# Expert blocks taken in turn from two halves of the block list, and a shared expert that starts before the routing is done

**Profiler page.** The page is one execution under the profiler, slowest core; times in us unless marked ns, Lnnn a source line. Parts: engine busy times, 40 slices in busy tenths (PEclk is TensorE's granted clock), DMA queues, the critical chain, the costliest instruction groups (busy, mean ns, idle before and its releaser), DMA issues.

```text
span 3169.7 us, 35780 instructions; the slowest of 8 cores (3085.3 to 3169.7 us)
## 1 busy us (share of the span) xinstructions
PE 2188.3 (69%) x11570; PEld 1089.7 (34%) x11570; DVE 1113.2 (35%) x1946; ACT 843.1 (27%) x1285; POOL 576.1 (18%) x777
## 2 busy tenths in 40 slices
PE   2575887777709999577677668043858769585787
PEld 2353555454504444233333334011313223122343
DVE  0043444444403222132233224134644544223666
ACT  0132333333201111021112112001224456393222
POOL 1221222211100100122222212122221121000122
PEclk9797888887759999798888889576978889798899
DMA  8827998895192222768776871722031120602111
GB/s 150 157 48 93 134 133 114 120 121 80 47 165 82 98 107 100 255 191 279 266 236 218 274 248 54 166 81 87 21 114 47 48 93 1 133 1 101 53 54 53
DMA packets 100884, 382.03 MB, mean 121 GB/s; under 512 B 32370, under 2 KB 49522, under 8 KB 88178
## 3 DMA queue, kind: packets, MB, share of 16 engines
q0 software_dynamic: 34000, 237.04, 34.7%
q1 hardware_dynamic: 66706, 142.72, 14.6%
HBM read 575.56 MB, written 131.33 MB: 223 GB/s over the span
## 4 chain that ended last, share of the span: by engine, by line
PE 48%; DMA 20%; DVE 11%; issue 7%; ACT 4%; another core or an unknown queue 4%; POOL 3%; SPq 1%; POOLq 1%; DVEq 0%; ACTq 0%
DMA m_bias<-b,m_bidx 8%; PE psm L1162 6%; PE psm L555 4%; DMA a_yb<-ys,slot 4%; PE psx L1162 4%; PE psm L1131 3%; PE psm L1123 3%; PE psx L1143 3%; PE psx L1636 3%; DMA d_xf<-xin 3%; PE psr L1598 3%; PE psm L679 2%; PE psm L1621 2%; DMA x<-a_ya 2%
## 5 line engine op out<-in xcount | busy, mean ns | idle before, releaser
L1674 ACT ACTIVATE a_p<-psm,a_negb 128x1024 bf16<-128x1024 f32 (+1 forms) x320 | 299.9, 986 | 286.4 <-PE psm L1621 284.0
L1162 PE MATMUL psm<-m_w,m_xT 128*128 128x512 bf16 x1248 | 277.9, 380 | 6.2 <-DMA m_w<-w3b,m_widx 4.8
L1636 PE MATMUL psx<-a_p,a_v 128*65 128x512 bf16 (+3 forms) x640 | 185.9, 374 | 97.5 <-DVE a_p L1759 52.6
L1162 PE MATMUL psx<-m_w,m_hT 128*128 128x512 bf16 x624 | 157.8, 411 | 36.5 <-ACT m_hT L1229 36.5
L1162 PEld LDWEIGHTS psm<-m_w,m_xT 128*128 128x128 bf16 x1248 | 121.9, 98 | 155.8 <-issue 10.7
L1225 ACT ACTIVATE m_h<-m_hb 128x512 bf16<-128x512 f32 x78 | 48.6, 630 | 441.9 <-DVE m_hb L1338 440.5
L1338 DVE TENSOR_TENSOR m_hb<-psm,m_bias 128x512 f32<-128x512 f32 x78 | 52.5, 689 | 237.3 <-DMA m_bias<-b,m_bidx 206.8
L1621 PE MATMUL psm<-a_qt,a_kt 64*128 64x512 bf16 (+3 forms) x640 | 120.3, 371 | 20.6 <-ACT a_p L1674 17.7
L782 ACT CAST d_PT<-psm 128x512 bf16<-128x512 f32 x96 | 57.0, 594 | 270.4 <-PE psm L589 270.4
L1131 PE MATMUL psm<-xb,m_w 128*128 128x512 bf16 x512 | 123.2, 384 | 4.8 <-DVE m_zh L1313 4.8
L1143 PE MATMUL psx<-m_w,m_zh 128*128 128x512 bf16 x512 | 113.2, 383 | 16.8 <-DVE m_xz L1327 12.5
(11 more groups left out here) (264 smaller groups left out, 3976.3 us busy)
## 6 DMA issues: line engine op xcount, KB each, us to landing
ys<-m_yt SPq DMA_DIRECT2D x39, 512.0 KB
w1b<-w1T POOLq DMA_DIRECT2D x8, 2048.0 KB, 29.8
w3b<-w3T POOLq DMA_DIRECT2D x8, 2048.0 KB, 30.4
w2b<-w2T POOLq DMA_DIRECT2D x8, 2048.0 KB, 30.1
xs<-c_zero SPq DMA_DIRECT2D x39, 256.0 KB, 23.0
m_xg<-xs SPq DMA_DIRECT2D x39, 256.0 KB
d_xf<-xin SPq DMA_DIRECT2D x16, 512.0 KB, 5.4
d_xtk<-xtok SPq DMA_DIRECT2D x16, 512.0 KB, 4.6
```

The costliest lines, as they stand in the source:

```text
L1162: i = t.matmul(bank[half][:], xT[:, d, :], w[:, d * D + half * 512:d * D + half * 512 + 512], start=d == 0, stop=d == ND - 1)
L1636: i = t.matmul(k.psx[hi][0:65, c0:512], q.V65[kb][:, h * 65:h * 65 + 65], q.P[s % 4][:, hi, c0:512], start=kb == 0, stop=kb == 4 * qc + 3)
L1674: i = s.activation(q.P[n % 4][:, :, c0:512], k.sp[n % 2][:, :, c0:512], AF.Exp, bias=q.negb[qc % 2][:, hp:hp + 1], scale=0.125)
```

**Starting point.**

- Profiled execution: 3171.41 us
- Span of its slowest core: 3169.7 us (the cores: 3085.3 to 3169.7)
- TensorE matmul busy: 2188.3 us (69%)
- VectorE busy: 1113.2 us (35%)
- ScalarE busy: 843.1 us (27%)
- GpSimd busy: 576.1 us (18%)
- Granted TensorE clock, mean: 0.842
- Moved by the core's DMA queues: 382.03 MB, mean 121 GB/s
- Chain that ended last: PE 48%, DMA 20% (bias gathers 8%), DVE 11%, issue 7%

**Reference program.**

```python
def _L0_ffn_ref(x, gate_w, w1, b1, w2, b2, w3, b3, sw1, sw2, sw3):
    xt = x.reshape(-1, D)                                  # D = H = 1024, E = 8, K = 2, I = 2048
    scores = jax.nn.softmax(xt @ gate_w.T, axis=-1)
    top_vals, idx = jax.lax.top_k(scores, K)
    xs = xt[:, None, :] * top_vals[:, :, None]
    y = jnp.zeros_like(xt)
    for e in range(E):
        mask = (idx == e)
        h = jax.nn.silu(jnp.einsum('tkd,hd->tkh', xs, w1[e]) + b1[e])
        x2 = jnp.einsum('tkh,dh->tkd', h, w2[e]) + b2[e]
        x3 = jnp.einsum('tkd,hd->tkh', xs, w3[e]) + b3[e]
        y = y + jnp.sum(x2 * x3 * mask[:, :, None], axis=1)
    z = jax.nn.silu(xt @ sw1.T) * (xt @ sw2.T) @ sw3.T
    return y + z

x = layernorm(x + L0_attn(x))      # delta rule, 4 heads of 256
x = layernorm(x + L0_ffn(x))
x = layernorm(x + L1_attn(x))      # causal softmax attention, 16 heads of 64
x = layernorm(x + L1_ffn(x))
```

**Patch.** The blocks are taken alternately from the first and the second half of the list, so that each weight buffer serves one half, and a gather is skipped when the block before it in the list has the same expert. Three of the six shared matrices are loaded during the first stage, into the projection buffers that are free by then, and the other three after the small constants. The routing becomes a generator whose pieces run between the shared expert's products. The scatters take place every third pair of products from the ninth on, the loads and stores of the shared expert's outputs are put in another order, and the bias gather goes ahead of the gather of w2.

```diff
+HALF = (NB + 1) // 2
...
+        if i == 12:
+            c.sig("l0_q_full").wait_ge(g, 3, 7)
+            load_shared(c, k, g, "sw1T", 0)
+        if i == NT - 2:
+            c.sig("l0_k_full").wait_ge(g, NT - 1, 1)
+            load_shared(c, k, g, "sw2T", 0)
+            c.sig("l0_v_full").wait_ge(g, NT - 1, 1)
+            load_shared(c, k, g, "sw1T", 1)
...
+def block(b):
+
+    return b // 2 if b % 2 == 0 else HALF + b // 2
+
+
 def scatter_tile(g, n):
 
-    return g * 4 + n // 4 if n % 4 == 2 else None
+    t, off = divmod(g * 16 + n - 8, 3)
+    return t if off == 0 and 0 <= t < NT else None
...
+    for t in range(2):
+        load_xa(t)
+        load_xz(t)
+    for g, n in shared_order():
+        t = scatter_tile(g, n)
+        if t is not None and t + 2 < NT:
+            load_xa(t + 2)
+        if n == 15:
+            for t in range(4 * g, 4 * g + 4):
+                store_z(c, k, y, t)
+                if 1 <= t < NT - 1:
+                    load_xz(t + 1)
...
+def load_shared(c, k, g, nm, ih):
+    m = k.m
+    buf = {"sw1T": (m.w1[0], m.w3[0]), "sw2T": (m.w1[1], m.w3[1]), "sw3T": (m.w2[0], m.w2[1])}[nm][ih]
+    c.sig(f"ld_{nm}{ih}").then_inc(g.dma_start(out=buf[:], in_=c.inp[nm][ih * 128:(ih + 1) * 128, :]), 0, by=16)
...
-    for n, (buf, nm, ih) in enumerate(((m.w1[0], "sw1T", 0), (m.w1[1], "sw2T", 0), (m.w3[0], "sw1T", 1),
-                                       (m.w3[1], "sw2T", 1), (m.w2[0], "sw3T", 0), (m.w2[1], "sw3T", 1))):
-        c.sig(f"ld_{nm}{ih}").then_inc(g.dma_start(out=buf[:], in_=c.inp[nm][ih * 128:(ih + 1) * 128, :]), 0, by=16)
+    c.sig("ld_mix").wait_ge(g, "all")
+    for nm, ih in (("sw2T", 1), ("sw3T", 0), ("sw3T", 1)):
+        load_shared(c, k, g, nm, ih)
...
         gather_w(c, k, g, "w3", b + 2)
+        gather_bias(c, k, g, b + 2)
         gather_w(c, k, g, "w2", b + 2)
-        gather_bias(c, k, g, b + 2)
...
-    i = g.indirect_dma_start(buf[:], None, src, bass.IndirectOffsetOnAxis(ap=m.widx[:, b:b + 1], axis=0),
+    i = g.indirect_dma_start(buf[:], None, src, bass.IndirectOffsetOnAxis(ap=m.widx[:, block(b):block(b) + 1], axis=0),
...
+            if s == 1:
+                count_rows()
...
-    done(v.tensor_tensor(m.same[:, 2:NB], m.eb[:, 2:NB], m.eb[:, 0:NB - 2], ALU.is_equal), "same")
-    done(v.memset(m.same[:, 0:2], 0.0), "same0")
+    done(v.tensor_tensor(m.same[:, 1:NB], m.eb[:, 1:NB], m.eb[:, 0:NB - 1], ALU.is_equal), "same")
+    for first in (0, HALF):
+        done(v.memset(m.same[:, first:first + 1], 0.0), ("first", first))
...
-    route_dve(c, k, v)
+    route = route_dve(c, k, v)
+    next(route)
     for g, n in shared_order():
...
         c.sig("m_zh").then_inc(v.tensor_tensor(m.zh[n][:], k.ps[2 + n % 2][:], m.g[n % 4][:], ALU.mult), g, n)
+        if g == 0 and n >= 1:
+            next(route, None)
```

**Estimate beforehand.** The prediction took three stretches of the stage between the two attentions to be bounded by transfers: 78 + 141 + 10 = 229 us gained, from 3172 to 2943 us, range 2895 to 2995.

**Outcome.** The kernel now needs 5.9% less time.

The changed kernel takes a median of 2973.97 us over 4 runs (2970.64 to 2987.76). The kernel before, timed again beside it, has a median of 3193.78 us over its 4 runs by now. Executions in which the cores of one die ran at a lower granted clock count in these medians, but not in the ratio, which is 0.9407 with a 95% interval of 0.9342 to 0.9471. So the kernel is 5.9% faster, which of 3172 us is 188; the two profiled spans, 3169.7 and 2968.9 us, differ by 200.8. Forecast were 229.

A forecast was written before the change was run, and what follows sets the result against it.

The forecast's parts named there:

- the opening of the stage: Between the barrier and the first shared product: 87.9 us, less 10 for a slow start and first routing piece, 78 us gained.
- the expert blocks: At seven changes of expert, some 155 us lost; refilling one buffer instead of both leaves 14, so 141 us gained.
- the end of the shared expert: Scatters finish ten product pairs earlier and z loads move; gathers still crowd the queue, so 10 us gained.
- The step about the cost of one change: At each of seven changes of expert in the blocks, 2 us of loss stay, 14 in all.
- The time of one refill: Refilling one weight buffer, 7.9 MB, takes 26 to 29 us at 270 to 300 GB/s, against some 25 between freeing and reuse.
- The bias gather: In the expert blocks, the bias passes ahead of w2, which is needed nine microseconds into the block; no separate size.
- the 87.9 us of empty time: In the opening, from the barrier at 879.2 us to the first shared product that counts, at 967.1.
- What was left out of the sum: The last attention iterations have idle DMA and slack to take the early loads; no size given.
- The way to a slower kernel: Over 39 blocks, throttle holds the tensor engine at 1.2 GHz, adding about 440 us, to some 3380; slower given 0.01.

**Why the mechanism held, and the sum was 30 to 40 us too high.**

The forecast sum was 78 us from the opening of the stage (from the end of the first attention to the first output product of the shared expert), 141 from the expert blocks and 10 from the end of the shared expert, 229 in all. From the slowest core before to the slowest core after, on which that sum was worked out, these were 72.6, 134.3 and a loss of 7.5. The step that failed most is the last: it is 17.5 us off and has the wrong sign.

**The end of the shared expert** was forecast to gain 10 us and lost 7.5 on the slowest cores, 8.0 in the median. The prediction noticed that the loads of the z tiles (the rows to which the shared expert's outputs are added) move, and took a gain without pricing it. In the changed kernel a tile's load is issued behind the store of the tile before, and so behind that tile's last sum. VectorE then waits for these loads, and TensorE behind it: the output products of the four groups of tokens span 27.8, 29.0, 28.8 and 47.3 us, where they spanned 27.8, 27.8, 27.8 and 42.3. In the last group one load takes 21.8 us, while the first weight gathers are on their way as well. With each load put ahead of that store, all else kept, the shared products take 291.4 us instead of 301.5. That is only 2 us less than before the change, so the earlier scatters, from which part of the 10 us was to come, brought next to nothing.

**The main cause, the blocks.** The prediction said that alternating between two halves of the block list refills one buffer at a change of expert instead of two, and that this gains 141 us. It gained 121 us in the median of the cores (629.9 to 509.0) and 134 between the slowest cores (646.9 to 512.6). With the blocks put back in list order, all else kept, the stretch took 613.4 us and the kernel 3118.64 instead of 2973.97 (profiled executions: 3106.20 and 2970.64): so the halves make 104 us, by far the largest part of the outcome. They save bytes, 326.99 MB instead of 382.03. With the halves kept but each new expert gathered for both of its first blocks (397.75 MB) the stretch was back at 609.3 us.

**The step about the cost of one change** took 2 us of loss for each of seven changes, 14 in all. On the slowest core of the changed kernel about 24 were lost. What the sum had wrong is the overlap: it let every change come alone. Five changes on this core cost 7.9 us together, less than forecast. But the two halves run side by side, and where a change in one fell on the block next to a change in the other, both buffers were refilled in a row (15.73 MB in 52 us) and 15.8 us were lost, against 21.8 at the change shown of the kernel before. The eight cores, which have different lists, bear this out: the three on which no two refills follow without a pause lost 4.7, 8.8 and 10.5 us from the first block to the last, the five on which they do lost 17.2 to 26.5. No run moved the changes apart, so this is read from the traces and not tested.

**The time of one refill** was set at 26 to 29 us, at 270 to 300 GB/s, against 25 us between the freeing of a buffer and its next use. That it was near is in part luck. The 270 is the mean of a window in which the DMA engines were busy for 0.79 of the time; with full engines the slowest core of the run with doubled gathers moved 302 to 330. Of that the blocks' own rows and outputs take 63 GB/s all the while, which the sum forgot. An estimated 240 to 270 are left, so 7.86 MB take 29 to 33 us. The Trainium skill, HBM Reference, under "Specifications (TRN2)", gives a core about 358 GB/s when both cores of a pair stream; the traces show 302 to 330 in windows of 50 us with the engines full on that core, below it, and 406 on another core of the same run, above it.

**The bias gather** was forecast to pass ahead of w2, which a block needs later, and that was right. Put behind w2 again, it makes the median stretch 9.5 us longer. It was not the cause that the chain before suggested by naming the bias at every change: with the bias ahead and the list order back, the chain named w2, and a change cost the same 18 to 23 us. Whichever gather lands last is named; the bytes ahead of it are the cost.

**The opening** was forecast at 78 us and gave 72.6 on the slowest cores, 66.7 in the median. The step that was mis-sized is the 87.9 us of empty time: it was counted to the first shared product on the chain, at 967 us, while the timeline shows PE (TensorE) at its first product at 951.3 after an idle time of 72.35 us. A chain leaves out work that ran in the shadow of something else. In the changed kernel PE starts at 877.2 and waits 4.5 us for the first routing part. Its first products are slow in both kernels: the granted clock is 0.50, that is 1.2 GHz, from 877 to 880 us (from 951 to 955 before), and a group of 8 products takes up to 3.62 us that later takes 1.73. The routing run ahead of the products, all else kept, makes the median opening 81.4 us; all six matrices loaded after the barrier, 95.9. The 23.8 us that are left of the 66.7 are put down to the small constants, which now go ahead of the bulk; no run tested that alone.

**What was left out of the sum** stayed where it was: the attention after the blocks takes 1184.5 us on the slowest core before (3169.7 less 1985.2) and 1186.3 on that after (2968.9 less 1782.6), and the early loads fit into the first stage, which ends at 879 us against 882 (medians). The way to a slower kernel, a clock at its lower level over all blocks, didn't come: in windows of 50 us over the changed kernel's blocks the granted clock was 1.00, that is 2.4 GHz, or little less, and 0.90 around the double change.

**What to carry to other kernels.**

When two buffers serve a sorted list, let each buffer serve a contiguous half of the list: every group's data is then fetched once and not once for each buffer, and where transfers bound the stretch, the saved bytes come back as time. Look, though, where two changes meet: halves that run side by side can ask for both refills at once, and the slowest core sets the time. To price such a refill, subtract the steady traffic of the stretch from the rate with full DMA engines first. And where the chain of waits is used to size an idle stretch, look in the timeline for the engine's first instruction after it, and price each load whose issue moves behind a store: the order of two instructions on a queue cost 10 us here.

**What the runs showed of the hardware that was not expected.**

Small loads beside bulk loads cost by their packets and not by their bytes. In the kernel before, five small constants were issued from 880.1 to 882.2 us on one queue, while six matrices of 2 MB were in flight on the other (KB, us from issue to landing):

```profile
m_bval<-c_bval SPq DMA_DIRECT2D x1, 156.0 KB, 13.1
...
m_su<-c_su SPq DMA_DIRECT2D x1, 32.0 KB, 37.7
m_one<-c_one SPq DMA_DIRECT2D x1, 32.0 KB, 49.0
m_id_bf<-c_id_bf SPq DMA_DIRECT2D x1, 32.0 KB, 60.4
m_pcol<-c_pcol SPq DMA_DIRECT2D x1, 0.5 KB, 25.3
```

They landed at 893.2, 905.8, 918.7, 930.5 and 942.6 us, each just ahead of a matrix: those landed at 895.2, 908.1, 920.6, 933.4 and 946.9, and the sixth at 960.2. The Trainium skill says in DMA: Bandwidth & Descriptors, under "Queues, rings and completion order", that each DMA engine takes the queues in turn, a packet at a time. The trace agrees. From 893.5 to 942.5 us both queues moved nearly the same number of packets, 557 and 560, though one moved 8.11 MB and the other 0.42 (packets, MB, share of the engines):

```profile
q0 software_dynamic: 557, 8.11, 97.0%
q1 hardware_dynamic: 560, 0.42, 3.8%
```

A constant and a matrix both fill 128 rows of a tile. So a constant of 0.5 or 32 KB took as long as the matrix beside it, some 12 us. Issued ahead of the bulk, the last constant landed after 2.09 us.

Bulk loads issued together on one queue landed one after the other: the six that were issued from 886.7 us on, in the run with all of them behind the barrier, landed at 906.7, 919.2, 931.4, 943.6, 955.6 and 969.4 us. That is 12.0 to 13.8 us each after the first, which took 20.0 while a load of rows on the other queue was still on its way, until 906.5.
